# Output stage by position instead of by head pair, and a reordered recurrence

**Trace summary.** One profiled execution on the slowest core, in us unless ns is written; L12 is line 12 of the kernel. 1 busy time (PEld: TensorE's weight loads), 2 busy tenths in 40 slices (PEclk: granted clock), 3 DMA queues, 4 the chain that ended last, 5 costly groups with the idle time before them and its releaser, 6 DMA issues. The chain is left out here.

```text
span 1908.6 us, 58899 instructions
## 1 busy us (share of the span) xinstructions
PE 1664.9 (87%) x22686; PEld 1266.1 (66%) x22845; DVE 1406.2 (74%) x3051; ACT 1092.8 (57%) x2550; POOL 1233.8 (65%) x1218
## 2 busy tenths in 40 slices
PE   4888888998898998898998886899995989899894
PEld 3677777777777777777777774899994444444442
DVE  2577777677777776776777777687753598999998
ACT  3677677776776776676777764223333454454640
POOL 1466776667667667666767666678873475757654
PEclk9899999999999999999999998999997999999997
DMA  6123223222222222222322102755543167676776
GB/s 206 52 85 100 87 85 102 85 91 96 89 87 96 91 95 85 93 94 85 102 85 91 57 35 74 256 149 179 173 140 73 40 147 171 155 173 154 176 177 155
DMA packets 106597, 218.02 MB, mean 114 GB/s; under 512 B 13008, under 2 KB 14416, under 8 KB 105552
## 3 DMA queue, kind: packets, MB, share of 16 engines
q1 hardware_dynamic: 96080, 180.68, 33.0%
q0 software_dynamic: 10240, 33.56, 6.0%
HBM read 147.08 MB, written 67.11 MB: 112 GB/s over the span
## 5 line engine op out<-in xcount | busy, mean ns | idle before, releaser
L318 POOL TENSOR_TENSOR rec_hn<-rec_hn,rec_out_w 128x512 f32<-128x512 f32 x128 | 199.3, 1557 | 213.6 <-DVE rec_hn L739 213.6
L1365 POOL TENSOR_TENSOR out_x_half<-out_x_half,ln_b 128x512 f32<-128x512 f32 x128 | 163.7, 1313 | 152.7 <-DVE out_z_half L1509 152.7
L296 POOL TENSOR_TENSOR rec_hrs<-rec_harg,rec_minus_half 128x8 f32<-128x8 f32 x128 | 213.1, 1664 | 10.0
L1396 ACT ACTIVATE out_ao<-out_o_ps,sigma_rows 128x512 f32<-128x512 f32 x128 | 88.0, 687 | 197.6 <-PE out_o_ps L1451 197.6
L705 DVE TENSOR_TENSOR rec_c<-rec_s_ps,rec_d 128x512 f32<-128x512 f32 x256 | 165.0, 686 | 38.0 <-PE rec_s_ps L426 34.8
L536 ACT ACTIVATE rec_d<-rec_l_ps 128x512 f32<-128x512 f32 x256 | 151.7, 593 | 61.3 <-PE rec_l_ps L450 60.5
L1003 PE MATMUL exp_q_ps<-exp_wqkv,exp_rows_t 128*128 128x192 f32 x1024 | 177.0, 326 | 0.0
L954 POOL DMA_INDIRECT exp_x_rows<-x_scratch,rowid x128 | 136.5, 1066 | 45.5 <-issue 25.0
L1003 PEld LDWEIGHTS exp_q_ps<-exp_wqkv,exp_rows_t 128*128 128x128 f32 x1024 | 165.4, 190 | 0.1
L472 PE MATMUL rec_o_ps<-rec_v_one,rec_c 128*64 128x65 f32 x4096 | 156.0, 231 | 1.4 <-issue 1.0
L1064 ACT ACTIVATE exp_rows_t<-exp_t_ps 128x512 f32<-128x512 f32 x128 | 69.4, 594 | 147.1 <-PE exp_t_ps L991 120.0
(11 more groups left out here) (220 smaller groups left out, 4417.9 us busy)
## 6 DMA issues: line engine op xcount, KB each, us to landing
rec_x_ring<-in_x SPq DMA_DIRECT2D x128, 256.0 KB, 3.0
rec_ctx_ring<-in_ctx SPq DMA_DIRECT2D x128, 256.0 KB, 3.1
x_scratch<-rec_x_ring SPq DMA_DIRECT2D x128, 256.0 KB, 2.0
out_x_half<-x_scratch SPq DMA_DIRECT2D x128, 256.0 KB, 5.6
out<-out_x_half SPq DMA_DIRECT2D x128, 256.0 KB, 4.0
exp_wqkv<-in_wqkv SPq DMA_DIRECT2D x4, 1536.0 KB, 7.4
exp_x_rows<-x_scratch,rowid POOLq DMA_INDIRECT x128
wo<-in_wo SPq DMA_DIRECT2D x1, 2048.0 KB
```

What stands on the lines that cost most here:

```text
L296: nc.gpsimd.tensor_tensor(hrs[:, G % 2], harg[:, G % 2], mhalf[:], ALU.pow).then_inc(hrs_done, 1)
L318: nc.gpsimd.tensor_tensor(h, h, w8[:], ALU.mult).then_inc(hw_done, 1)
L1365: nc.gpsimd.tensor_tensor(xt[H % XR][:, q, :], xt[H % XR][:, q, :], lb[:], ALU.add).then_inc(xb_done, 1)
```

**Starting point.**

| | us |
|---|---|
| median of 3 executions (1901.15 to 1908.03) | 1907.59 |
| the profiled execution, its own time | 1910.44 |
| its span | 1908.6 |
| TensorE busy in the span | 1664.9 (87%) |
| VectorE busy | 1406.2 (74%) |
| GpSimd busy | 1233.8 (65%) |
| ScalarE busy | 1092.8 (57%) |

**Computes.**

```python
def _L0_xattn_ref(q, k, v, ...):      # q = norm(x), k = v = ctx; here the batch is 32, S 512, 8 heads of 64
    log_D = cumsum(log_sigmoid(fg)) differences under a causal mask + ig
    D = jnp.exp(log_D - max_log_D)
    C = qk * D
    normalizer = jnp.maximum(jnp.abs(C.sum(-1, keepdims=True)), jnp.exp(-max_log_D))
    h = jnp.einsum('bhst,bhtd->bhsd', C / (normalizer + EPS), vh)
    # norm of h per head, times out_w
...
# _L0_ffn_ref: at every position each of 16 experts takes 2 of the 32 tokens (one per batch entry)
hg = jnp.take_along_axis(...)          # the chosen tokens
q, k, v = hg @ Wq + bq, hg @ Wkv + bkv
p = jax.nn.softmax(att, axis=1)
av = jnp.einsum('hbij,hbjd->hbid', p, v)
ao = jnp.einsum('hbid,hde->hbie', av, Wo) + bo
outs = jnp.zeros_like(t).at[b_ids, tok].add(ao)
y = t + outs                           # then a layer norm with ln_g and ln_b, and x + that
```

**Patch.** In the recurrence, the two matmuls with a matrix of zeros that opened the accumulation in `o_ps` are gone, and the first real matmuls (k = 0) open it. The state update's matmuls stand behind the first decay matrix of the next chunk. In the last step of each group of four the gate transposes and the transposes of the normalised input change places with the products. ScalarE and VectorE issue some gate steps later or in another order.

In the expert stage, the three lookup tables of the output stage are turned by small matmuls directly into their final layout.

In the output stage, the projections are made transposed (`wo` as weights, with the bias added on eviction), written so that the 32 rows of a position lie side by side, turned back by four transposes per tile into 128 rows of 4 positions x 32 rows, and scaled. One 128 x 128 matrix of 0 and 1 and one matmul make each tile. The attention sums of later chunks are made on GpSimd alone.

(Removed functions of the output stage are in the listing above and left out here; so are the changes of the expert stage.)

```diff
...
-        nc.gpsimd.memset(zeros[:], 0.0)
...
@@ -457,14 +455,12 @@
             if c > 0:
                 pe.wait_ge(qe_done, inner(g))
                 pe.wait_ge(st_done, outer(g - 1))
-                for e in range(2):
-                    nc.tensor.matmul(o_ps[e][:, 0:KC * V], ident_bf[:], zeros[:], start=True, stop=False)
                 for k in range(KC):
                     for s in range(0, P, DH):
                         for e in range(2):
                             r = slice(DH * e, DH * (e + 1))
                             nc.tensor.matmul(o_ps[e][s:s + DH, k * V:(k + 1) * V], qe[g % 2][r, k, s:s + DH],
-                                             state[r, k, :], start=False, stop=False)
+                                             state[r, k, :], start=(k == 0), stop=False)
             for e in range(2):
                 pe.wait_ge(c_done, 2 * g + e + 1)
                 for k in range(KC):
@@ -473,30 +469,38 @@
                                               v1[:, g % VR, 2 * k + e, :], start=(c == 0),
                                               stop=(c == 0 or k == KC - 1))
             mm.then_inc(o_full, 1)
-            if c < NC - 1:
-                pe.wait_ge(kw_done, outer(g))
-                after(pe, st_done, outer(g) - 1)
-                for k in range(KC):
-                    for e in range(2):
-                        h = 2 * k + e
-                        mm = nc.tensor.matmul(u_ps[DH * e:DH * (e + 1), k * V:(k + 1) * V], kw[:, outer(g) % 2, h, :],
-                                              v1[:, g % VR, h, :], start=True, stop=True)
-                mm.then_inc(u_full, 1)
+
+        def updates(g):
+            pe.wait_ge(kw_done, outer(g))
+            after(pe, st_done, outer(g) - 1)
+            for k in range(KC):
+                for e in range(2):
+                    h = 2 * k + e
+                    mm = nc.tensor.matmul(u_ps[DH * e:DH * (e + 1), k * V:(k + 1) * V], kw[:, outer(g) % 2, h, :],
+                                          v1[:, g % VR, h, :], start=True, stop=True)
+            mm.then_inc(u_full, 1)
 
         for g in steps:
+            last = g % 4 == 3
             if valid(g):
                 scores(g)
             if valid(g + 8):
                 turn_ctx(g + 8)
-            if valid(g + 1) and (g + 1) % 4:
+            if valid(g + 1) and not last:
                 log_inter(g + 1)
-            if order.gate_key(g, 0):
+            if order.gate_key(g, 0) and not last:
                 gate_group(order.gate_key(g, 0))
             if valid(g):
                 products(g)
+            if order.gate_key(g, 0) and last:
+                gate_group(order.gate_key(g, 0))
+            if valid(g + 8) and last:
+                turn_hat(g + 8)
             if valid(g + 1):
                 log_decay(g + 1, 0)
-            if valid(g + 8):
+            if valid(g) and not last:
+                updates(g)
+            if valid(g + 8) and not last:
                 turn_hat(g + 8)
             if order.gate_key(g, 1):
                 gate_group(order.gate_key(g, 1))
@@ -646,17 +650,17 @@
                 put_hat(g + 8)
             if valid(g + 9):
                 normalise(g + 9)
-            if 0 <= n < nb and g % 4 == 0:
-                log_sigmoid(n)
-            if 0 <= n < nb and g % 4 == 2:
-                gate_weights(n)
-                parts(n, 0)
             if valid(g + 10) and g % 2 == 0:
                 input_variances(g + 10)
             if valid(g + 1):
                 decay_matrix(g + 1, 1)
             if valid(g - 3):
                 put_x1(g - 3)
+            if 0 <= n < nb and g % 4 == 0:
+                log_sigmoid(n)
+            if 0 <= n < nb and g % 4 == 2:
+                parts(n, 0)
+                gate_weights(n)
             if valid(g - 4) and g % 4 == 3:
                 token_variances(g // 4 - 1)
 
@@ -807,7 +811,7 @@
             if valid(g):
                 weigh(g, 0)
                 weigh(g, 1)
-            if order.gate_key(g, 0):
+            if order.gate_key(g, 0) and g % 4 < 3:
                 gate_step(order.gate_key(g, 0))
             if valid(g - 1):
                 peaks(g - 1)
@@ -819,18 +823,22 @@
                 variances(g - 1)
             if valid(g + 9) and g % 2:
                 input_offsets(g + 9)
+            if order.gate_key(g, 0) and g % 4 == 3:
+                gate_step(order.gate_key(g, 0))
+            if valid(g - 2):
+                residual(g - 2)
             if valid(g) and g % 4 < 3:
                 advance(g)
-            if order.gate_key(g, 1):
+            if order.gate_key(g, 1) and g % 4 < 3:
                 gate_step(order.gate_key(g, 1))
             if valid(g + 11):
                 input_moments(g + 11)
-            if valid(g - 2):
-                residual(g - 2)
+            if valid(g - 3):
+                token_moments(g - 3)
+            if order.gate_key(g, 1) and g % 4 == 3:
+                gate_step(order.gate_key(g, 1))
             if order.gate_key(g, 2):
                 gate_step(order.gate_key(g, 2))
-            if valid(g - 3):
-                token_moments(g - 3)
...
-    ones = sb("ones", [P, P], BF16)
     mhalf = sb("mhalf", [P, 4])
-    t1 = sb("part1", [P, NE, DH])
-    av = [sb(f"av{i}", [P, NE, DH]) for i in range(2)]
-    avz = sb("av_t", [P, HP, P, 2, 2])
-    ao = [sb(f"ao{b}", [P, HP, E]) for b in range(2)]
-    dist = sb("distance", [P, 4, 2 * P])
-    hot = [hot0, sb("hot1", [P, HP, 2 * P])]
+    t1 = sb("part1", [P, HP, DH])
+    av = [sb(f"av{p}", [P, HP, DH]) for p in range(2)]
+    avt = [sb(f"av_t{p}", [P, HP, 2, P]) for p in range(2)]
+    aot = [sb(f"ao_t{p}", [P, KC, 32, 2 * NE]) for p in range(2)]
+    ao = [sb(f"ao{p}", [P, E]) for p in range(4)]
+    dist = sb("distance", [P, P])
+    hot = [sb(f"hot{p}", [P, P]) for p in range(4)]
     xt = [sb(f"x1_half{r}", [P, 4, E]) for r in range(XR)]
     zt = [sb(f"z_half{r}", [P, 4, E]) for r in range(ZR)]
     stat = [sb(f"stat{r}", [P, 4, 6]) for r in range(2)]
     agg = [sb(f"agg{r}", [P, 4, 2]) for r in range(2)]
     ve = [sb(f"ve{r}", [P, 4]) for r in range(2)]
     rs = [sb(f"rs{r}", [P, 4]) for r in range(2)]
-    t_ps = [psum(f"t_ps{i}") for i in range(2)]
-    o_ps = [psum(f"o_ps{i}") for i in range(2)]
-    z_ps = [psum(f"z_ps{r}") for r in range(4)]
+    t_ps = psum("t_ps")
+    p_ps = [psum(f"p_ps{i}") for i in range(2)]
+    r_ps = [psum(f"r_ps{i}") for i in range(2)]
+    z_ps = [psum(f"z_ps{r}") for r in range(3)]
 
...
-    x_view = x1_dram.rearrange("n (b r m j) e -> b m j n r e", r=4, m=2, j=4)
-    o_view = out.rearrange("n (b r m j) e -> b m j n r e", r=4, m=2, j=4)
-
-    def half_tiles(t, H):
-        return t[:, H // 2 * 8:H // 2 * 8 + 8].rearrange("p (r m) -> p m r", m=2)[:, H % 2]
+    x_view = x1_dram.rearrange("n (b t j) e -> b j n t e", t=4, j=4)
+    o_view = out.rearrange("n (b t j) e -> b j n t e", t=4, j=4)
...
-        nc.gpsimd.memset(avz[:], 0.0)
-        nc.gpsimd.memset(ones[:], 1.0)
         nc.gpsimd.memset(mhalf[:], -0.5).then_inc(pool_set, 1)
         pool.wait_ge(pool_set, 1)
 
...
+        def attend(c, n):
+            i, q = divmod(n, 2)
+            k = 4 * c + n
+            hs = slice(8 * q, 8 * q + 8)
+            p = att[:, c, :].rearrange("p (h i j) -> p h i j", i=2, j=2)[:, hs, i]
+            full = [P, HP, DH]
+            pool.wait_ge(av_done, k)
+            pool.wait_ge(at_full, k - 1)
+            nc.gpsimd.tensor_tensor(av[n % 2][:], vall[:, c, hs, 0, :], p[:, :, 0].unsqueeze(2).broadcast_to(full), ALU.mult
+                                    ).then_inc(t0_done, 1)
+            nc.gpsimd.tensor_tensor(t1[:], vall[:, c, hs, 1, :], p[:, :, 1].unsqueeze(2).broadcast_to(full), ALU.mult
+                                    ).then_inc(t1_done, 1)
+            pool.wait_ge(t0_done, k + 1)
+            pool.wait_ge(t1_done, k + 1)
+            nc.gpsimd.tensor_tensor(av[n % 2][:], av[n % 2][:], t1[:], ALU.add).then_inc(av_done, 1)
+
+        for n in range(2):
+            attend(1, n)
         for H in range(HALVES):
             for q in range(4):
                 pool.wait_ge(z_read, 4 * H + q + 1)
                 nc.gpsimd.tensor_tensor(xt[H % XR][:, q, :], xt[H % XR][:, q, :], lb[:], ALU.add).then_inc(xb_done, 1)
             pool.wait_ge(agg_done, 4 * H + 4)
...
+            nc.gpsimd.tensor_tensor(ve[H % 2][:], agg[H % 2][:, :, 1], epsv[:, 4 * H:4 * H + 4], ALU.add).then_inc(ve_done, 1)
             pool.wait_ge(ve_done, H + 1)
             if H >= 2:
                 pool.wait_ge(out_done, 4 * (H - 1))
             nc.gpsimd.tensor_tensor(rs[H % 2][:], ve[H % 2][:], mhalf[:], ALU.pow).then_inc(rs_done, 1)
...
+            c, n = divmod(H + 2, 8)
+            if n < 4 and c + 1 < NC:
+                attend(c + 1, n)
+
+    def projected(u):
+        return z_ps if u in (1, 3) else p_ps
 
     @block.scalar
     def _(act):
         act.wait_ge(pool_set, 1)
 
...
+        def put_sums(k):
```

(194 more changed lines are left out.)

152 lines of the change are left out of this document (11 added, 141 removed).

**Estimate beforehand.** The prediction took TensorE to bound the recurrence, and VectorE's 6% idle share to cap the output stage's steady gain. Terms of 35 + 13 + 12 = 60 us off 1907.6 gave 1848, forecast as 1850 us, range 1818 to 1884.

**Outcome.** The edit saved 3.1% of the run time.

| | us |
|---|---|
| before, median of 4 executions (1901.15 to 1909.69) | 1907.81 |
| after, median of 4 executions (1844.25 to 1850.22) | 1848.59 |
| ratio of after to before, 95% interval | 0.9692 (0.9663 to 0.9721) |
| span of the profiled execution, before and after | 1908.6, 1848.4 |

The change makes the kernel 59 us faster. The two traces say where the 60.2 us between the spans came from. Stages are marked by the first operation of the next one; the first sum is VectorE's first addition from PSUM in the output stage.

What follows compares the result with a forecast made beforehand.

Steps and rivals of the forecast that it cites:

- 35 (recurrence): Recurrence: 20 us for dropping the clearing matmuls plus 15 us for the new order of calls, 35 us less.
- The clearing matmuls, counted at 20 us: Recurrence: dropping the pair saves about 0.3 us not overlapped in each of 96 steps, 29 us; counted at 20 us.
- if TensorE stays the limit: Recurrence: condition on the 29 us from dropping the clearing matmuls; TensorE was busy 356.51 of 400 us.
- The order, counted at 15 us, 53 at most: Recurrence: products ahead of the gate rows' transposes can fill TensorE's 1.65 us gap 32 times, 53 us at most; counted 15.
- new waits: Recurrence: the other reorderings can open new waits, and the state update comes later; no separate size given.
- The steady part of the output stage, counted at 13 us, 23 at most: Output stage: shorter TensorE list gives back only VectorE's 6% over 393 us, 23 us at most; 13 counted for ScalarE's load.
- The start, counted at 12 us: Output stage before the first sum: four contiguous copies for eight strided ones and no large memset save some 12 us.
- The way to the other side: Output stage: strided evictions taking twice 1.09 us add 80 us, ending about 1,940 us; slower by over 0.5% had chance 0.06.

**Why the prediction was right on the time and wrong in its parts.**

The prediction said 1850 us; 1848.6 was measured. Its sum, 35 (recurrence) + 13 (steady part of the output stage) + 12 (its start) = 60 us, met 37.6, 20.1 and 4.8, with 2.3 lost in the expert stage, which took 270.5 to 275.4 us whichever form it had: 60.2 us. The total is near by luck: misses inside its terms cancel, and one part of the gain, the clock, was in none of them.

**The main cause of the outcome.** Some 36 of the 59 us come from the order of calls in the recurrence: with the clearing matmuls put back in the changed kernel, the recurrence is still 36.0 us shorter than before. Two things gain there. The first is that TensorE does the products while the split gate rows are being made. Moved alone in the old kernel, the gate rows' transposes (with VectorE's copy of them) shortened the recurrence by 45.3 us, and TensorE's wait for GpSimd, 40.0 us between 60 and 1100 us, was gone. The second is the granted clock: before, it fell to 0.50 nine times for a few microseconds in the steady part of the recurrence, and a group of four steps with a fall took 36.2 to 36.9 us where most others took 34.7 to 35.2, together about 13 us (an estimate); with the change, and with the gate rows moved alone, it stayed at 1.00 there. What makes it fall was not isolated: falls were found only in the two kernels in which TensorE still waits for the gate rows ahead of the products, nine before and three with only the clearing dropped. The rest comes from the output stage: 24.9 us from its first operation to the end.

**The clearing matmuls, counted at 20 us.** It was argued that 96 steps lose 0.3 us each, 29 us at most, since TensorE is the limit. In the old order, dropping them alone took 29.4 us off, but not by this reckoning: groups without a fall of the clock became 0.49 us shorter, 0.16 us for each of three steps and some 16 us in all, and most of the rest came with the clock, which fell three times instead of nine. That the total met 29 is luck. In the changed order they are worth 1.6 us. The step that failed is "if TensorE stays the limit": it was busy 92% and still was not the limit. Moving the state update back behind the products took 19 us of busy time off TensorE and only 1.8 us off the recurrence.

**The order, counted at 15 us, 53 at most.** It brought 36.0 us with the clearing kept. The prediction took the 1.65 us wait once per group as the whole prize, which leaves out the clock (some 13 of the 36 us; the clock of 0.98 stood in its own row of 400 to 800 us). It discounted the prize heavily for "new waits" and named one suspect, the later state update; putting that back gained only the 1.8 us above. The cost is on VectorE. The change puts the residual sum, which needs GpSimd's product with `out_w`, ahead of the state update. VectorE waited 0.4 us there before and 93.2 us after, in 1040 us. With that sum alone put back behind the state update and the input moments, the recurrence fell by 26.9 us and the kernel to 1824.8 us; in the steady part the clock is at 1.00 with and without that. The Trainium skill (PSUM — Partial Sum Buffer, "Engine vs sequencer instructions") says that the queues of ScalarE, VectorE and GpSimd are strictly first in, first out; the trace agrees, in that nothing behind the waiting sum was begun earlier. How the delay travels from VectorE to TensorE was only argued: TensorE's wait for the eviction of the turned x1, 31.2 us, fell to 0.4 with it, which fits, but was not isolated.

**The steady part of the output stage, counted at 13 us, 23 at most.** The reason was right: TensorE's shorter list gives the period to VectorE. A regular group went from 11.91 to 10.83 us, 31 periods, 33.5 us (31 x 11.905 - 31 x 10.825). The step that was mis-sized is the bound from VectorE's average idle share of 6%, which mixes regular groups with those in which the attention sums are made. Of the 33.5 us, 12.7 are given back between the first sum and the last group's: the groups outside the regular rhythm add 34.9 us to the 31 periods (370.5 - 335.6), before 22.2 (391.2 - 369.1). The eight later groups with sums take 13.4 to 14.1 us each and add 23.5 us, as much as before (24.5 us), though VectorE no longer computes any part of them: four of its operations stretch from 2.73 to 5.35 us beside GpSimd's three. Four of these groups take 14.1 us and not 13.4: in each of the four the clock falls to 0.50 for a part, and in the first VectorE waits 1.03 us for TensorE ahead of a sum. The first two groups, which carry sums as well and come right behind the start, add 8.6 us. Giving one of each three operations back to VectorE shortened the stage by 7.1 us. The Trainium skill (SBUF — State Buffer, "Who interferes with whom") states that a VectorE instruction with two inputs in SBUF contends with a GpSimd instruction that reads SBUF, and one with at most one does not. The trace agrees: the sum whose other input is in PSUM stays at 681 ns beside GpSimd's additions of `ln_b`, while the stretched operation reads `out_z_half` and `ln_g` from SBUF.

**The start, counted at 12 us.** 4.8 us were measured. That the spreading copies and the large memset would go was right. The term left out the clock: the first projections run at a granted clock of 0.50, and TensorE now makes five units of 16 small matmuls (32 records in the trace) before the first tile. The timeline shows the same unit in the start and 22 us later:

```profile
1434.34 3.68 PE L1392 MATMUL out_p_ps<-out_av_t,wo 64*128 64x64 f32 x32 [0.69 <-ACT out_av_t L1333]
...
1456.82 2.00 PE L1392 MATMUL out_p_ps<-out_av_t,wo 64*128 64x64 f32 x32
```

Five units at 3.6 us in place of 2.0 are 8 us (an estimate), about the 7 us that are missing. Before, too, the first projections began at 0.50, but the clock was at 1.00 for most of them. A start at the higher clock was not tried, so this share is argued and not shown.

**The way to the other side**, a kernel of about 1,940 us, was that strided evictions of 128 partitions cost twice the 1.09 us of the 64-partition copy. They took 723 ns, so that copy was no guide to them. (The sum of its three terms is 14.7 us, not 14.8; nothing hangs on it.)

**What to carry to other kernels.**

Test each part of a reordering by itself. Here one moved pair of calls gained 45 us in the recurrence, another moved call lost 27, and the bundle's 38 us hid both. Read the granted clock beside the waits: part of what a removed wait seems to give can be the clock, and two edits cannot both be paid for it. Before an operation that waits for a slow engine is moved ahead in an in-order queue, read what stands behind it. Where two engines slow each other, as VectorE and GpSimd did here (5.35 against 2.73 us), a busy share of 95% isn't a floor: look at whether the same operation takes longer beside the other engine, and move work towards the engine whose operations are stretched if that shortens the stretch by more than the work costs.

**What the runs showed of the hardware.**

- TensorE was busy 13.92 of 14.00 us with the first projections (fp32, 64 rows, 64 columns moving), and the granted clock stayed at 0.50. In the kernel before, with full 128x512 matmuls at the same place, it was 0.50 in the first of the two rows below and 1.00 in the second.

```profile
1434.30:1448.30 14.00, 13.92 (x128) 13.73 (x128) 0.00 (x0) 3.92 (x6) 5.02 (x5) 0.50 0.41 82
```

```profile
1477.50:1482.00 4.50, 4.11 (x6) 1.89 (x8) 0.00 (x0) 0.71 (x2) 0.00 (x0) 0.50 0.00 0
1483.50:1489.00 5.50, 5.50 (x16) 2.28 (x14) 0.00 (x0) 3.44 (x5) 0.00 (x0) 1.00 0.00 0
```

- A fall of the granted clock to 0.50 for a few microseconds cost a group of four recurrence steps about 1.5 us (36.2 to 36.9 us against mostly 34.7 to 35.2), and showed as 0.95 in the group's row.

- The order of the same matmuls changes TensorE's time. From the first product to the turning of the normalised input it takes 646.16 - 643.94 = 2.22 us in the old order (products, update, decay matrix) and 651.70 - 649.24 = 2.46 us in the new one (products, decay matrix, update), the fp32 update now standing between bf16 and fp32 work; why that costs time is not shown. With the update put back, 19 us of TensorE's busy time went.
